# Last batch in two token halves, expert biases put into PSUM by products, cross scores in row halves, residual through the array

**Trace summary.** How to read it: one execution, slowest core, us unless ns; L and a number is a source line. 1 busy time by engine, 2 the same in 40 slices (tenths; PEclk the granted TensorE clock), 3 DMA queues, 4 the chain that set the end, 5 groups by cost and what they waited for, 6 DMA issues and landing times.

```text
span 291.5 us, 7148 instructions
## 1 busy us (share of the span) xinstructions
PE 237.8 (82%) x2862; PEld 145.6 (50%) x2862; DVE 193.4 (66%) x377; ACT 159.7 (55%) x322; POOL 124.6 (43%) x209
## 2 busy tenths in 40 slices
PE   5607679899999987899987998995998757787973
PEld 4403336554565643555753555652564332466863
DVE  6348989877898966778795678841124426529971
ACT  3311238678785675686566687686540253533561
POOL 6480434635735456563145563275241110004582
PEclk9965957999999999999999999999799999979998
DMA  6190033321052140266812024200079960000012
GB/s 181 42 212 0 2 80 97 86 46 28 22 139 87 65 145 4 73 153 171 240 36 73 3 74 147 78 1 0 2 212 297 370 133 0 2 0 2 1 57 87
DMA packets 22896, 25.14 MB, mean 86 GB/s; under 512 B 3072, under 2 KB 15696, under 8 KB 22864
## 3 DMA queue, kind: packets, MB, share of 16 engines
q1 hardware_dynamic: 22432, 24.28, 29.4%
q10 hardware_dynamic: 432, 0.42, 0.6%
HBM read 16.89 MB, written 1.05 MB: 62 GB/s over the span
## 4 chain that ended last, share of the span: by engine, by line
PE 50%; DVE 23%; ACT 9%; POOL 8%; issue 6%; DMA 1%; SPq 0%; POOLq 0%; DVEq 0%
PE pv_bank L1202 11%; PE ring L1179 6%; PE s_pair L1144 6%; DVE negmax L1513 5%; ACT probs L930 3%; PE ring L1265 3%; DVE negmax L1508 2%; PE s_pair L1153 2%; PE s_pair L1329 2%; POOL oT L833 2%; PE ring L1100 2%; DVE stats L1455 2%; PE s_pair L1228 2%; PE ring L1259 1%; PE s_pair L1235 1%
## 5 line engine op out<-in xcount | busy, mean ns | idle before, releaser
L930 ACT ACTIVATE probs<-ring 128x512 f32<-128x512 f32 (+2 forms) x192 | 98.3, 561 | 47.6 <-PE ring L1179 47.1
L1513 DVE TENSOR_REDUCE negmax<-s_pair 128x2 f32<-128x832 f32 (+2 forms) x96 | 85.0, 905 | 10.5 <-PE s_pair L1144 5.8
L1144 PE MATMUL s_pair<-k_stack,q_stack 64*128 64x160 bf16 (+3 forms) x320 | 50.7, 304 | 21.4 <-DMA q_stack<-qp 8.2
L731 POOL TENSOR_SCALAR_AFFINE_SELECT probs<-probs 128x512 f32<-128x512 f32 (+2 forms) x80 | 42.0, 548 | 39.1 <-ACT probs L930 39.0
L1179 PE MATMUL ring<-q_stack,k_stack 64*128 64x512 bf16 (+4 forms) x320 | 52.9, 293 | 4.1 <-ACT probs L930 4.0
L1202 PE MATMUL pv_bank<-probs,v_aug 128*18 128x256 f32 (+4 forms) x896 | 47.9, 337 | 0.0
L1144 PEld LDWEIGHTS s_pair<-k_stack,q_stack 64*128 64x128 bf16 x320 | 17.3, 95 | 46.2 <-DVE negmax L1513 15.9
L1153 PE MATMUL s_pair<-causal,identw 64*128 64x64 bf16 (+1 forms) x512 | 35.0, 212 | 0.0
L1153 PEld LDWEIGHTS s_pair<-causal,identw 64*128 64x128 bf16 x512 | 28.2, 99 | 4.6 <-issue 0.8
L1202 PEld LDWEIGHTS pv_bank<-probs,v_aug 128*18 128x18 f32 x896 | 21.5, 97 | 15.5 <-issue 3.5
L1179 PEld LDWEIGHTS ring<-q_stack,k_stack 64*128 64x128 bf16 x320 | 21.1, 97 | 16.3 <-ACT probs L930 8.3
(11 more groups left out here) (226 smaller groups left out, 397.7 us busy)
## 6 DMA issues: line engine op xcount, KB each, us to landing
w_early<-in_L_ffn_e_W SPq DMA_DIRECT2D x16, 256.0 KB, 3.1
probs<-in_L_ffn_e_W SPq DMA_DIRECT2D x16, 256.0 KB, 7.7
q_stack<-qp SPq DMA_DIRECT2D x24, 128.0 KB, 2.7
k_stack<-kp SPq DMA_DIRECT2D x21, 136.0 KB, 2.5
k_stack<-in_L_ffn_e_Wg SPq DMA_DIRECT2D x8, 256.0 KB, 2.9
x<-in_x SPq DMA_DIRECT2D x4, 256.0 KB, 3.1
w_early<-in_L_ffn_e_Wg SPq DMA_DIRECT2D x4, 256.0 KB, 2.8
q_stack<-in_L_ffn_e_Wg SPq DMA_DIRECT2D x4, 256.0 KB, 3.5
```

Source lines behind the costliest of these rows:

```text
L731: ins = nc.gpsimd.affine_select(out=v, in_=v, compare_op=ALU.is_ge, fill=0.0, base=ahead, pattern=[[0, HG], [1, P - ahead]], channel_multi ...
L930: nc.scalar.activation(probs[group % 2][:, 2 * u + g, 0:cols], single_bank(("E", group, u, g))[:, 0:cols], ACT.Exp, scale=SCALE).then_inc( ...
L1144: mm = nc.tensor.matmul(bank[:, g, at:at + hi - lo], q[rows, s, P * tile:P * (tile + 1)], keys[rows, s, lo:hi], start=(m == 0), stop=(kind ...
L1513: nc.vector.tensor_reduce(m[:, MAX_AT[kind], :, p], bank[:, :, 0:hi - lo], AX.X, ALU.max, negate=True).then_inc(scores_reduced, 1)
```

**Starting point.**

| | us |
|---|---|
| time, median of 3 (lowest to highest) | 293.81 (293.17 to 297.37) |
| profiled execution, its own time | 293.44 |
| span of the profiled execution | 291.5 |

**Computes.**

```python
# B=4 batches, T=512 tokens, D=128, H=16 heads of 8, MEM=32, S=16 slots = 16 experts, F=512
x = x + xattn(layernorm(x), ctx)      # causal, 16 heads, keys = 32 context rows and 512 tokens
xn2 = layernorm(x)
o = slots + mha(slots, xn2, xn2, d_W*)              # 16 slots of each batch read the 512 tokens
h = layernorm(o) * ln_g + ln_b                      # one expert for each slot
u = silu(h @ W1[e] + b1[e]);  g = silu(h @ Wg[e] + bg[e])
o = o + (u * g) @ W2[e] + b2[e]
x = x + mha(xn2, o, o, c_W*)                        # cross attention: tokens read 16 slots, 16 heads
```

**Change tried.**

- The finish of batch 3 gets code of its own: up to the scores of the slots each step exists twice, for tokens 0 to 255 and 256 to 511, and the steps of the two halves alternate. The last steps of batch 2's finish (`pT`, `pv`, `sum`) move behind the last group, among the steps of batch 3.
- All products that nothing reads are taken out.
- The expert biases are cut into three bf16 parts by GpSimd during the attention, and a bf16 product of 96 rows puts them into PSUM ahead of the expert products, which accumulate on them; ScalarE's silu reads PSUM. Six of the eight bias products stand ahead of the slots' transposed rows. The transfers that spread the biases over 128 partitions (2 MB) go, and so do VectorE's eight additions.
- The slots' layernorm takes two fused operations where it took three, and one addition is made while GpSimd works.
- The cross scores are made from heads 0 to 7 and 8 to 15 in separate products of 64 rows and 128 columns, where one product had 128 rows and 256 columns. There are two pairs of banks in turn in place of four banks.
- The residual is added by a product with the identity in front of the mixing products; ScalarE (VectorE for the last two pairs) copies the result out, GpSimd no longer adds it. The results leave through four buffers.
- Three of the four spreads of the keys over heads go from VectorE to GpSimd.

```diff
+LAST = {'tok': [271, 279], 'divide': [278, 280], 'att': [280, 283], 'att_copy': [282, 284], 'out': [284, 286], 'residual': [286, 292], 'stats': [290, 292], 'rstd': [292, 294], 'norm': [294, 296], 'xn2T': [292, 296], 'xn2T_copy': [298, 300], 'sd': [298, 302, 302, 304], 'max': [302, 306], 'exp': [304, 308], 'recip': [308, 308], 'vd': [306, 308], 'vd_copy': [306], 'pT': [310, 314], 'pT_copy': [310, 318], 'qc': [308, 310], 'qc_copy': [311], 'pv': [320], 'sum': [322], 'plus': [298]}
+X_BATCHES = ((0, 1, 2, 3),)
+EXPERT_A = {'zero': [273], 'oh': [340], 'rows': [340], 'pow': [339], 'head': [342], 'turn_h': [343], 'copy_h': [344], 'bias': [302, 304, 340, 341, 342, 342, 408, 409], 'up': [404, 405, 406, 407, 411, 412, 415, 416], 'silu': [404, 405, 406, 407, 409, 410, 412, 413], 'times': [404, 405, 406, 407], 'turn': [410, 413, 417, 419], 'copy': [408, 411, 414, 415], 'down': [414, 418, 420, 423], 'y': [408, 409, 412, 413], 'yT': [421, 422, 424, 425], 'o2': [410, 411, 414, 415], 'kcv': [426], 'kc_copy': [416], 'kh': [415, 430, 432, 434], 'vh': [430, 432, 434, 436], 'vo': [430, 432, 434, 435], 'vo_copy': [434, 437], 'silu_table': [326], 'exp_table': [427]}
+CROSS = {'scores': [429, 431, 439, 447, 455, 463, 473, 481], 'shift': [432, 440, 448, 456, 464, 474, 482, 490], 'exp': [435, 443, 451, 459, 469, 477, 485, 493], 'sum': [441, 449, 457, 465, 475, 483, 491, 499], 'norm': [442, 450, 458, 468, 476, 484, 492, 500], 'mix': [456, 464, 474, 482, 490, 498, 506, 514], 'turn': [449, 457, 465, 475, 483, 491, 499, 507], 'copy': [450, 458, 468, 476, 484, 492, 500, 508], 'out': [457, 465, 475, 483, 491, 499, 507, 515], 'last': [454, 462, 472, 480, 488, 496, 504, 512]}
+BIAS_AT = 13
+BIAS_EVERY = 7
+BIAS_PLACE = 90
+EXPERTS = (EXPERT_A,)
+TAIL_END = max(max(at) for table in (EXPERT_A, CROSS) for at in table.values()) + 1
...
-            def keep_clock(products):
-
-                for _ in range(products):
-                    nc.tensor.matmul(pv_bank[:, :], identb[:, :], kp[:, 0, 0:T], start=True, stop=True)
...
+                if step == "tok":
+                    pe.wait_ge(oT_copied, 2 * B)
+                    if k == 0:
+                        free_last(0, False)
+                    for t in tiles:
+                        for gp in range(2):
+                            at = 2 * P * (t % 2) + P * gp
+                            mm = nc.tensor.transpose(s_pair[0][:, k, at:at + P], oT[:, gp, P * t:P * (t + 1)], ident[:, :])
...
+                if step == "xn2T":
+                    pe.wait_ge(tail["norm"], k + 1)
+                    pe.wait_ge(tail["attT_copied"], k + 1)
+                    for t in tiles:
+                        mm = nc.tensor.transpose(ring[k][:, P * t:P * (t + 1)], xn2[:, t, :], ident[:, :])
+                    mm.then_inc(tail["xn2T"], 1)
...
+                if step == "sd":
+                    h, c = divmod(k, 2)
+                    half = slice(2 * P * h, 2 * P * (h + 1))
+                    pe.wait_ge(tail["xn2T_copied"], h + 1)
+                    pe.wait_ge(tail["x_added"], c + 1)
+                    mm = nc.tensor.matmul(s_pair[0][:, c, half], qd_fold[:, P * c:P * (c + 1)], xn2T[:, half],
+                                          start=True, stop=True, skip_group_check=True)
+                    mm.then_inc(tail["sd"], 1)
...
+            def bias(a, m):
+
+                g, k = divmod(m, 2)
+                if m == 0:
+                    pe.wait_ge(bias_placed, 16 * 9)
+                    free_last(1, False)
+                elif m == 2:
+                    pe.wait_ge(ad_done, B)
+                elif m == 3:
+                    pe.wait_ge(qc_done, B)
+                elif m == 4:
+                    pe.wait_ge(tail["pT_copied"], 2)
+                elif m >= 6:
+                    pe.wait_ge(silu_done, 8 * a + m - 5)
+                nc.tensor.matmul(up_bank[m % 6], expert_of[:, P * g:P * (g + 1)], bias_parts[k][:, :],
+                                 start=True, stop=False, skip_group_check=True)
+
+            def up(a, m):
+
+                g, k = divmod(m, 2)
+                if m < 2:
+                    pe.wait_ge(hT_copied, 2 * a + m + 1)
+                if m == 0:
+                    pe.wait_ge(w1_in, 16 * S)
+                if m == 1:
+                    pe.wait_ge(wg_in, 16 * 12)
+                if m == 7:
+                    pe.wait_ge(wg_late_in, 16)
+                for j in range(HG):
+                    mm = nc.tensor.matmul(up_bank[m % 6][32 * j:32 * j + 32, :], hT[a][:, HG * g + j, :],
+                                          (w1, wg)[k][HG * g + j], start=False, stop=True, skip_group_check=True)
...
+            def c_scores(pair):
+
+                b, half = divmod(pair, 2)
+                if b == 0:
+                    pe.wait_ge(kheads_done, 1)
+                else:
+                    pe.wait_ge(kheads_late, b)
...
+                for r in range(2):
+                    t = 2 * half + r
+                    for g in range(2):
+                        rows = slice(ROWS * g, ROWS * (g + 1))
+                        mm = nc.tensor.matmul(c_bank[pair % 2][:, g, P * r:P * (r + 1)], qcT[rows, b, P * t:P * (t + 1)],
+                                              kc_heads[rows, b, PAIRS * g:PAIRS * (g + 1), :].rearrange("p h s -> p (h s)"),
+                                              start=True, stop=True, skip_group_check=True)
+                mm.then_inc(c_scored, 1)
...
+            def c_mix(pair):
+
+                b, half = divmod(pair, 2)
+                pe.wait_ge(x_plus, b + 1)
+                pe.wait_ge(vo_copied, max(b // 2, pair % 2) + 1)
+                if pair >= 2:
+                    pe.wait_ge(y_done, pair - 1)
+                for r in range(2):
+                    nc.tensor.matmul(mix_bank[pair % 2][:, D * r:D * (r + 1)], ident[:, :], x[:, b, 2 * half + r, :],
+                                     start=(r == 0), stop=False, skip_group_check=True)
+                pe.wait_ge(c_copied, pair + 1)
+                for r in range(2):
+                    for c in range(2):
+                        mm = nc.tensor.matmul(mix_bank[pair % 2][:, D * r:D * (r + 1)],
+                                              c_probT[pair % 2][:, P * (2 * c + r):P * (2 * c + r + 1)],
+                                              vo[:, b, c, :], start=False, stop=(c == 1), skip_group_check=True)
+                mm.then_inc(c_mixed, 1)
+
+            for step in PROJECT_ORDER:
...
-                for r in range(2):
-                    t = 2 * half + r
-                    mm = nc.tensor.matmul(c_banks[pair % 4][:, 256 * r:256 * (r + 1)], qcT[:, b, P * t:P * (t + 1)],
-                                          kc_heads[:, b, :, :].rearrange("p h s -> p (h s)"), start=True, stop=True)
-                mm.then_inc(c_scored, 1)
...
-            for n in range(P_END):
-                finish(B - 1, n)
-
-
...
+            def silu(a, m):
+
+                g, k = divmod(m, 2)
+                act.wait_ge(up_ready, 8 * a + m + 1)
+                if 4 * a + g >= 2:
+                    act.wait_ge(uv_done, 4 * a + g - 1)
+                nc.scalar.activation((ub, gb)[k][g % 2], up_bank[m % 6], ACT.Silu).then_inc(silu_done, 1)
...
+            def mix_copy(pair):
+
+                act.wait_ge(c_mixed, pair + 1)
+                if pair >= 4:
+                    act.wait_ge(out_sent[pair % 4], 16 * (pair // 4))
+                nc.scalar.activation(y[:, pair % 4, :, :].rearrange("p t d -> p (t d)"),
+                                     mix_bank[pair % 2], ACT.Copy).then_inc(y_done, 1)
...
-            def add_bias(g, k):
-                n = 2 * g + k
-                if n == 0:
-                    dve.wait_ge(b1_in, 16 * 2 * HG)
-                dve.wait_ge(up_ready, n + 1)
-                nc.vector.tensor_tensor((ub, gb)[k][g % 2], up_banks[n % len(up_banks)][:, :], (b1_rows, bg_rows)[k][:, g, :],
-                                        ALU.add).then_inc(silu_in, 1)
...
+                if step == "head":
+                    o, h, made = o_rows[0:rows, :], h_rows[0:rows, :], 6 * a
+                    dve.wait_ge(o_chain, made + 3)
+                    nc.vector.scalar_tensor_tensor(out=h, in0=o, scalar=o_mv[0:rows, 0:1], in1=ln_g[0:rows, :],
+                                                   op0=ALU.subtract, op1=ALU.mult).then_inc(o_chain, 1)
+                    nc.vector.tensor_tensor(o, o, b2_rows[0:rows, :], ALU.add).then_inc(o_chain, 1)
+                    dve.wait_ge(o_pool, 2 * a + 3)
+                    dve.wait_ge(o_chain, made + 5)
+                    nc.vector.scalar_tensor_tensor(out=h, in0=h, scalar=rstd[0:rows, 0:1], in1=ln_b[0:rows, :],
+                                                   op0=ALU.mult, op1=ALU.add).then_inc(o_chain, 1)
...
-            for pair in range(POOL_PAIRS, 2 * B):
-                c_result(pair)
+                dve.wait_ge(out_sent[pair % 4], 16 * (pair // 4))
```

(157 more changed lines are left out.)

925 lines of the change are left out of this document (509 added, 416 removed).

**Effect.** The kernel now needs 3.1% less time.

| | before | with the change |
|---|---|---|
| time, median (lowest to highest), us | 294.72 (293.17 to 297.37) | 285.56 (285.34 to 285.67) |
| ratio of the times | | 0.969, 95% interval 0.965 to 0.974 |
| profiled execution, its own time and its span, us | 293.44, 291.5 | 285.56, 283.8 |

A forecast was written before the change was run, and what follows sets the result against it. The last 75 us, with little overlap, were taken to bound: short-step chain, experts on TensorE, cross attention on VectorE. Gains of 13.5 us less 3.5 for the clock give 10 net, 293.8 to 284 us, range 278.5 to 289.5.

The forecast's parts named there:

- Start of the last batch: Before batch 3's finish: starting batch 3 ahead of batch 2's last steps saves 2 us.
- Finish: First reciprocal of batch 3 to its slot sum, 19.2 us before: overlapping halves save 3 us, slot maxima order 1.5 us.
- The overlap: In batch 3's finish: two halves overlap transposes, copies and statistics, put at 3 us.
- Taking both slot maxima before the first division: In batch 3's finish: this order of steps saves 1.5 us.
- the clock's cost in this stretch: Without the removed products, half clock in part of the finish; included in 3.5 us given back with the experts' start.
- Experts: Without the 0.7 us bias step and VectorE-ScalarE interference, eight bias products cost less than they free: 3 us gained.
- the two places named for it: Half clock expected in part of the finish and at the start of the experts; 3.5 us given back.
- Cross attention: VectorE's two reductions, 0.68 and 0.65 us a pair, keep the pace; edges give 1 us, result buffers about 2.2.
- gain only at its edges: Cross attention: halved score products and the residual on the array give 1 us with the spread keys.
- the buffers: At the end: four result buffers remove the final 3.8 us wait for a buffer, of which about 2.2 us count.
- layernorm: The fused slot layernorm gives 0.8 us.

**Why the prediction was right, and where not.**

**The main cause.** The kernel went from 294.7 to 285.6 us above all because the last batch's finish, a chain of short steps through all engines, now runs as two halves that overlap. With the same instructions made to wait for both halves at each step up to the slot scores, the kernel took 293.2 us: 7.6 us of the gain were gone. Two things are in these 7.6 us. At full clock the overlap shortens the finish by 4.9 us (20.1 us with joined halves and gaps filled with useless products, 15.2 us with the change). And it leaves TensorE's clock less to lose: 12.2 us of products stand in its 17 us and the granted clock is 1.00, while the joined halves without fills spent 13.8 us at 0.51; 30 products that nothing reads, put into that kernel, brought it back from 293.2 to 287.7 us.

**Start of the last batch, 2 us forecast, 3.1 measured.** Moving the last steps of batch 2 behind the last groups was worth more than its place in the order: with them put back the kernel took 288.9 us, 3.4 more. The last two groups of the attention had shrunk from 19.4 us (clock 0.91) to 15.7 (clock 1.00). The 3.1 is read from one execution of each kernel and is loose: in three other kernels with the same instructions up to there, batch 3's transposes began at 212.7, 213.2 and 216.0 us where they begin at 214.4 here. The gains of the two undos (7.6 and 3.4) add up to more than the whole; that an undo also moves the clock is seen in the first of them.

**Finish, 4.5 us forecast, 4.05 measured.** The sum was right, its parts were not. The overlap was put at 3 us and gave 4.9. Taking both slot maxima before the first division was put at 1.5 us; it was not measured apart, and the kernel with joined halves and filled gaps, which has that order too, needs 20.1 us for its finish, no less than the 19.2 of before (its chain now holds 0.44 and 0.49 us of batch 2's last steps). I took the clock's cost in this stretch off as well, and in this execution there was none. That was in part luck: the same overlapped finish ran at a clock of 0.90 and took 16.7 us in two other kernels, the one with nine useless products behind it and the one with the residual moved back.

**Experts, 3 us forecast, nothing measured; the gain and the loss were both there.** At full clock they take 15.7 us, seen with nine useless products put back ahead of them, against 18.3 before, 2.6 less. The 18.3 held 1.7 us of TensorE idle for VectorE behind the last added bias, and then 3.7 us at a clock of 0.54, which cost about 1.7 us (an estimate: 0.46 of 3.7). So at like clocks only some 0.9 us is the work itself; how much the bias products alone gave is not measured. In the changed kernel the clock fell just there and the first 32 products took 6.45 us, which brings the stretch to 18.5, so 2.8 us were lost. The loss stood at the start of the experts, the second of the two places named for it. The forecast gave back 3.5 us for the clock; 2.8 were lost, but the kernel before already lost about 1.7 in its experts, so the change cost about 1.1. Gain and clock were both put 2 us and more too high, and it is luck that the two errors cancel.

**Cross attention, 3.2 us forecast, 0.15 measured: the step that failed.** The prediction said that VectorE would keep the pace and that moving the residual to the array and halving the scores "gain only at its edges". It priced what left the other engines and not what arrived at TensorE. There a pair is now 0.44 + 0.65 + 0.64 + 0.89 = 2.62 us of products, 0.64 of them the residual, above the 2.25 us at which VectorE went before. From the first to the last reciprocal of the eight pairs 15.4 us passed before (267.5 to 282.9) and 16.8 after (259.7 to 276.5). That took back what the edges gave: 1.3 us at the end, where four buffers removed the wait for a transfer (8.6 us from the last reciprocal to the end before, 7.3 after), and 0.25 at the beginning. These edges, 1.55 us together, had been put at 3.2 (1 for scores, residual and spread keys, 2.2 for the buffers). With the residual back on GpSimd and VectorE TensorE's pace was 2.34 us a pair, the reciprocals took 15.9 us and the cross attention 29.9 in place of 30.6; the time was 284.4 us, which by itself does not tell it from the changed kernel.

**The sum.** The forecast of 284 us was 1.6 us low. Start and finish together gave 7.2 us where 6.5 were forecast, layernorm 0.55 for 0.8, experts with the clock's loss 0.2 us lost for 0.5 lost, cross attention 0.15 for 3.2. These are 7.7 us of the profiled executions; the medians differ by 9.2, since the profiled execution of the kernel before was one of its faster ones. The halved scores did what they could: 0.65 us a pair where products over all rows took 1.15 before. The Trainium skill, in "TensorE: Matmul & The Clock Gate", section "Part 3: Packing small matmuls — row/col tiling", says that products in different row groups of the array run at the same time. The trace agrees: four products of 64 rows x 128 columns took 0.65 us and two of 128 rows x 256 columns 1.15 us, 512 columns either way.

**What to carry to other kernels.**

When a serial chain must be left exposed at the end, split it in two and let the halves alternate before filling its gaps with useless products: the overlap shortens the chain (4.9 us here) and leaves fewer gaps in which the clock can fall, though it did not hold the clock in every kernel. Such products in a single gap decided only the stretch behind it here; measure the whole end, because the clock may fall at the next gap. Before work is moved to an engine that "has room", add up its time per round in that stretch: 0.64 us a pair made TensorE the slowest engine there.

**What the runs showed of the hardware.**

- TensorE's granted clock fell from full (2.4 GHz) to half (1.2 GHz) after several short gaps as well. Ahead of the fall at about 233.6 us its gaps were 0.69, 0.85 and 1.44 us, with 2.18 us of products in the 4 us from 231 to 235. In the kernel before it fell at about 255.4 us, behind one gap of 1.73. The Trainium skill, in "TensorE: Matmul & The Clock Gate", section "Why this matters for your kernels", warns of one idle gap longer than any of these; here the clock fell without one.
- The same instructions did not meet the fall at the same place: the finish of the changed kernel ran at 1.00, and the identical finish at 0.90 in the kernel with nine such products behind it and in the one with the residual moved (16.7 us both times against 15.2). With the nine products that nothing reads the experts got 2.8 us shorter and the whole kernel 0.5 us: here a gain by clock in one stretch was moved rather than made.
